# The handover from attention to the feed-forward layer in an 8-core transformer block: last pair's copies and stores, weight mixing, weight loads

### What is the reference?

```python
# x (4, 1024, 512) float32; 16 heads of 32; hidden layer of 2048
x = layernorm(x + attention(x, w_qkv, w_out))    # causal, softmax over keys, then @ w_out
x = layernorm(x + ffn(x))
# ffn:
x = fwht(x * SU_ug) / 64                         # Walsh-Hadamard transform over 512
x_up   = x @ W_up.T   * (Wscale_ug[:2048] * 64)
x_gate = x @ W_gate.T * (Wscale_ug[2048:] * 64)
x = silu(x_gate) * x_up
x = fwht(x * SU_dp) / 64                         # over 2048
x = x @ W_down.T * (Wscale_dp * 64)
```

### What was edited?

In the loop the last pair's two heads are copied from PSUM by two engines, the even head by ScalarE and the odd one by VectorE, and the two rows of sums are stored ahead of the two heads; the reciprocal waits for the sums alone, the normalisation for the heads. VectorE mixes weight tile 0 before that copy instead of between the residual's low parts and the normalisation, and tile 1 behind the first layernorm instead of ahead of its statistics; ScalarE makes tile 1's high part behind the transform's high parts. All four low parts of the residual come behind the last reciprocal, and GpSimd makes weight tile 0's low part ahead of the first two low parts of the down weight's rotation. TensorE adds all four residuals before the last products of the output weight. Three loads, two quarters of the down weight and the output weight, are issued at tiles 6, 11 and 16 of the attention loop instead of ahead of it.

```diff
--- before.py
+++ after.py
@@ -283,6 +283,7 @@
         v_done = sem("v_copied")
         pv_done, o_read = sem("pv_done"), sem("o_read")
         o_st = [sem(f"o_stored{s}") for s in range(4)]
+        last_out, last_sums = sem("last_odd_head_read"), sem("last_sums_stored")
         inverse_done = sem("inverse_done")
         inverse_ld = [sem(f"inverse_ld{s}") for s in range(2)]
         half_normed, o_hi_done, o_split = sem("half_normalised"), sem("o_hi"), sem("o_split")
@@ -411,11 +412,17 @@
                     if row0 == 0 and kt >= 2:
                         sp.wait_ge(o_split_early, kt - 1)
                         sp.wait_ge(inverse_ld[kt % 2], 16 * (kt // 2))
+                    if pair == PAIRED - 1:
+                        sp.wait_ge(last_out, 1)
+                        for one in range(2):
+                            sp.dma_start(sum_cols[1][(row0 + one) * DH:(row0 + one + 1) * DH, :],
+                                         o_out[1][one * ODD_HEAD + DH:one * ODD_HEAD + VW, :]).then_inc(last_sums, 16)
                     for one in range(2):
                         dst = slice((row0 + one) * DH, (row0 + one + 1) * DH)
                         first = one * ODD_HEAD
-                        sp.dma_start(sum_cols[kt % 2][dst, :],
-                                     o_out[pair % 2][first + DH:first + VW, :]).then_inc(o_st[pair % 4], 16)
+                        if pair < PAIRED - 1:
+                            sp.dma_start(sum_cols[kt % 2][dst, :],
+                                         o_out[pair % 2][first + DH:first + VW, :]).then_inc(o_st[pair % 4], 16)
                         sp.dma_start(o_half[kt % 2][dst, :],
                                      o_out[pair % 2][first:first + DH, :]).then_inc(o_st[pair % 4], 16)
 
@@ -446,14 +453,9 @@
                     sp.dma_start(k_dram[:, m * P:(m + 1) * P, :].rearrange("c p n -> p c n"),
                                  words(stage_k[m]).rearrange("p c b o g -> p c (b o g)")).then_inc(k_staged[m], 16)
                 load_max(0)
-                for i in range(2):
-                    sp.dma_start(wd_raw[i], io["wd"][i]).then_inc(wd_ld[i], 16)
+                sp.dma_start(wd_raw[0], io["wd"][0]).then_inc(wd_ld[0], 16)
                 load_max(1)
                 staged_wait(sp, q_staged[2:] + k_staged[2:])
-                sp.wait_ge(bf_done, BUTTERFLY)
-                sp.dma_start(wd_raw[3], io["wd"][3]).then_inc(wd_ld[3], 16)
-                sp.wait_ge(consts_done, 1)
-                sp.dma_start(wo_raw, io["wout"]).then_inc(wo_ld, 16)
 
                 def load_wug(f):
                     if f >= 2:
@@ -473,6 +475,14 @@
                         sp.wait_ge(s_full, g)
                         for row in range(3):
                             load_pair(pair + PAIRS, row)
+                    if g == PER_PAIR + 1:
+                        sp.dma_start(wd_raw[1], io["wd"][1]).then_inc(wd_ld[1], 16)
+                    if g == 2 * PER_PAIR + 1:
+                        sp.wait_ge(bf_done, BUTTERFLY)
+                        sp.dma_start(wd_raw[3], io["wd"][3]).then_inc(wd_ld[3], 16)
+                    if g == 3 * PER_PAIR + 1:
+                        sp.wait_ge(consts_done, 1)
+                        sp.dma_start(wo_raw, io["wout"]).then_inc(wo_ld, 16)
                     for kt in range(3):
                         if inverse_at(kt) + 1 == g:
                             load_inverse(kt)
@@ -561,9 +571,9 @@
                     nc.gpsimd.tensor_tensor(four(rot_part[1][r % 2]), rot_in(r),
                                             four(words(rot_part[0][r % 2])), ALU.subtract).then_inc(rot_split, 1)
 
+                low_wug(0)
                 for r in rots_at(0):
                     low_rot(r)
-                low_wug(0)
                 low_wug(1)
                 for f in range(FT):
                     if f + WUG_AHEAD < FT:
@@ -643,7 +653,9 @@
                         act.wait_ge(wo_ld, 16)
                         act.wait_ge(s_full, last_tile(H - 5) + 1)
                         nc.scalar.copy(wo[0][:, k, :], wo_raw[:, k, :]).then_inc(wo_hi, 1)
-                pair_out(PAIRED - 1)
+                act.wait_ge(pv_done, NT)
+                act.wait_ge(o_st[1], 128)
+                nc.scalar.copy(o_out[1][0:VW, :], psum[0:VW, OUT_BANKS[1] * BANK:OUT_BANKS[1] * BANK + QN]).then_inc(o_read, 1)
                 o_high(2)
                 act.wait_ge(res_ld, 16)
                 for t in range(TT):
@@ -666,7 +678,6 @@
                         act.wait_ge(rows_read, AT[("inverse", 3, 0)] + 1)
                     nc.scalar.copy(o_part[0][:, KT - 1, cols], o_half[1][:, cols]).then_inc(o_hi_done, 1)
                 high_wug(0)
-                high_wug(1)
                 act.wait_ge(small_ld, 64)
                 act.wait_ge(scales_done, 4)
 
@@ -688,6 +699,7 @@
                 for n, k in enumerate(BLOCKS):
                     act.wait_ge(xt_full, n + 1)
                     nc.scalar.copy(xt[0][:, k, :], bank(k)).then_inc(xt_hi, 1)
+                high_wug(1)
                 load_table(ACT.Silu)
 
                 def high_h(f):
@@ -770,8 +782,11 @@
                                         ALU.mult).then_inc(scales_done, 1)
 
                 def inverse(kt):
-                    for pair in (2 * kt, 2 * kt + 1):
-                        dve.wait_ge(o_st[pair % 4], 64 * (pair // 4 + 1))
+                    dve.wait_ge(o_st[2 * kt % 4], 64 * (kt // 2 + 1))
+                    if kt < KT - 1:
+                        dve.wait_ge(o_st[(2 * kt + 1) % 4], 64 * (kt // 2 + 1))
+                    else:
+                        dve.wait_ge(last_sums, 32)
                     nc.vector.reciprocal(sum_cols[kt % 2], sum_cols[kt % 2]).then_inc(inverse_done, 1)
 
                 def row_item(n):
@@ -833,8 +848,6 @@
                         dve.wait_ge(wo_hi, k + 1)
                         nc.vector.tensor_tensor(wo[1][:, k, :], wo_raw[:, k, :], words(wo[0][:, k, :]),
                                                 ALU.subtract).then_inc(wo_done, 1)
-                row_item(AT[("inverse", 2, 0)])
-                o_low(2)
                 def mix(f):
 
                     dve.wait_ge(wug_ld[f % 2], 16 * (f // 2 + 1))
@@ -844,19 +857,26 @@
                     for col, op in enumerate((ALU.add, ALU.subtract)):
                         nc.vector.tensor_tensor(dst[:, :, :, col], src[:, :, :, 0], src[:, :, :, 1], op).then_inc(mix_done, 1)
 
+                row_item(AT[("inverse", 2, 0)])
+                dve.wait_ge(pv_done, NT - LAG)
+                mix(0)
+                dve.wait_ge(pv_done, NT)
+                dve.wait_ge(o_st[1], 128)
+                odd = slice(ODD_HEAD, ODD_HEAD + VW)
+                nc.vector.tensor_copy(o_out[1][odd, :], psum[odd, OUT_BANKS[1] * BANK:OUT_BANKS[1] * BANK + QN]
+                                      ).then_inc(last_out, 1)
+                o_low(2)
                 def residual_low(t):
                     dve.wait_ge(res_hi, t + 1)
                     nc.vector.tensor_tensor(x_res[1][:, t, :], x_own[:, t, :], words(x_res[0][:, t, :]),
                                             ALU.subtract).then_inc(res_done, 1)
 
-                residual_low(0)
                 inverse(3)
-                for t in range(1, TT):
+                for t in range(TT):
                     residual_low(t)
-                dve.wait_ge(pv_done, NT)
-                mix(0)
                 n = AT[("inverse", 3, 0)]
                 dve.wait_ge(rows_full, n + 1)
+                dve.wait_ge(o_st[3], 96)
                 for half, done_sem in enumerate((half_normed, rows_read)):
                     cols = slice(half * QN // 2, (half + 1) * QN // 2)
                     nc.vector.tensor_tensor(o_half[1][:, cols], o_half[1][:, cols], bank(ROW_BANKS[n % 2])[:, cols],
@@ -866,7 +886,6 @@
                     dve.wait_ge(o_hi_done, KT + half)
                     nc.vector.tensor_tensor(o_part[1][:, KT - 1, cols], o_half[1][:, cols],
                                             words(o_part[0][:, KT - 1, cols]), ALU.subtract).then_inc(o_split, 1)
-                mix(1)
 
                 def inverse_std(t):
                     dve.wait_ge(std_done, t + 1)
@@ -887,6 +906,7 @@
                     if t > 0:
                         inverse_std(t - 1)
                 inverse_std(TT - 1)
+                mix(1)
                 for n, k in enumerate(BLOCKS):
                     dve.wait_ge(xs_hi, n + 1)
                     nc.vector.scalar_tensor_tensor(xs[1][:, k, :], bank(TURN_BANKS[k]), su_ug[:, k:k + 1],
@@ -1108,19 +1128,19 @@
                         if k == KT - 2 and t == TT - 2:
                             row_item(AT[("inverse", 3, 0)])
 
+                for t in range(TT):
+                    pe.wait_ge(res_done, t + 1)
+                    for part in range(2):
+                        nc.tensor.matmul(bank(t), eye_r[:, :], x_res[part][:, t, :], start=False, stop=False)
```

(8 more changed lines are left out.)

### Where does the old version spend its time?

The page is one execution under the profiler, slowest core; times in us unless marked ns, Lnnn a source line. Parts: engine busy times, 40 slices in busy tenths (PEclk is TensorE's granted clock), DMA queues, the critical chain, the costliest instruction groups (busy, mean ns, idle before and its releaser), DMA issues.

```text
span 326.5 us, 4326 instructions; the slowest of 8 cores (322.3 to 326.9 us)
## 1 busy us (share of the span) xinstructions
PE 311.9 (96%) x1581; PEld 230.5 (71%) x1581; DVE 178.1 (55%) x368; ACT 141.1 (43%) x209; POOL 177.9 (54%) x89
## 2 busy tenths in 40 slices
PE   4899999999999999999997999999999999999993
PEld 1688888876565555555665888888888888888882
DVE  0743616788666656662297777465564552322265
ACT  2235621215545545578648564545435444122210
POOL 4616299939999999991045075674665750000000
PEclk9699999999999999999999999999999999999998
DMA  5969999998735670132321042321311000000002
GB/s 66 294 168 210 397 216 222 263 276 295 199 87 113 133 157 18 26 123 83 97 66 65 23 164 73 112 83 64 128 67 64 0 2 0 0 2 1 1 32 96
DMA packets 14829, 36.63 MB, mean 112 GB/s; under 512 B 3844, under 2 KB 4696, under 8 KB 13784
## 3 DMA queue, kind: packets, MB, share of 16 engines
q1 hardware_dynamic: 14808, 36.36, 40.3%
HBM read 26.80 MB, written 5.24 MB: 98 GB/s over the span
## 4 chain that ended last, share of the span: by engine, by line
PE 86%; DVE 7%; DMA 3%; ACT 1%; SPq 1%; issue 1%; DVEq 0%
PE psum L1168 27%; PE psum L1075 11%; PE psum L1193 11%; PE psum L1004 8%; PE psum L971 7%; PE psum L1033 7%; PE psum L1057 6%; PE psum L1030 3%; DMA raw<-in_wqkv 2%; PE psum L1155 2%; PE psum L1061 1%; PE psum L1138 1%; DVE x_own_res_lo L849 1%; PE psum L995 1%; DVE stats L884 1%; DVE wug_mixed L845 1%
## 5 line engine op out<-in xcount | busy, mean ns | idle before, releaser
L1168 PE MATMUL psum<-xt,wug_part 128*128 128x512 f32 x384 | 90.1, 390 | 0.0
L1168 PEld LDWEIGHTS psum<-xt,wug_part 128*128 128x128 f32 x384 | 72.1, 188 | 15.6
L555 POOL TENSOR_TENSOR wug_part<-wug_mixed,wug_part 128x1024 fp32r<-128x1024 f32 x16 | 39.2, 2455 | 45.0 <-ACT wug_part L627 45.0
L634 ACT ACTIVATE probs<-psum 128x1024 f32<-128x1024 f32 (+1 forms) x40 | 37.6, 940 | 34.8 <-PE psum L1061 34.6
L797 DVE CUSTOM_DVE_ANT_0 masked_rows<-psum,row_mask 128x256 f32<-128x256 f32 (+1 forms) x64 | 34.2, 557 | 17.5 <-PE psum L1004 16.3
L1193 PE MATMUL psum<-wd_hi,h_part 128*128 128x512 f32 (+1 forms) x136 | 39.9, 376 | 0.0
L1075 PE MATMUL psum<-probs,v_all 128*33 128x512 f32 (+7 forms) x256 | 38.4, 413 | 0.0
L1004 PE MATMUL psum<-k_stacks,q_stacks 96*128 96x512 f32 (+1 forms) x96 | 36.9, 413 | 0.1
L845 DVE TENSOR_TENSOR wug_mixed<-wug_raw 128x512 f32<-128x512 f32 x32 | 30.6, 999 | 0.3 <-POOL wug_part L555 0.3
L910 DVE SCALAR_TENSOR_TENSOR hidden<-psum,ws_ug,silu 128x512 f32<-128x512 f32 x16 | 12.0, 752 | 34.3 <-PE psum L1168 32.8
L561 POOL TENSOR_TENSOR rot_part<-wd_raw,rot_part 128x512 fp32r<-128x512 f32 x16 | 21.1, 1320 | 15.2 <-ACT rot_part L656 15.2
(11 more groups left out here) (112 smaller groups left out, 423.6 us busy)
## 6 DMA issues: line engine op xcount, KB each, us to landing
wug_raw<-in_wug SPq DMA_DIRECT2D x16, 512.0 KB, 3.4
wd_raw<-in_wd SPq DMA_DIRECT2D x4, 1024.0 KB, 10.9
q_stacks<-q_parts SPq DMA_DIRECT2D x24, 128.0 KB, 3.8
k_stacks<-stage_k SPq DMA_DIRECT2D x24, 128.0 KB, 3.8
k_stacks<-k_parts SPq DMA_DIRECT2D x12, 256.0 KB, 5.0
q_parts<-stage_q SPq DMA_DIRECT2D x4, 512.0 KB, 11.0
k_parts<-stage_k SPq DMA_DIRECT2D x2, 1024.0 KB, 8.4
raw<-in_wqkv SPq DMA_DIRECT2D x7, 256.0 KB, 7.5
```

The lines of the kernel that those rows point to most:

```text
L555: nc.gpsimd.tensor_tensor(wug[f % 3][1], mixed_of(f), words(wug[f % 3][0]), ALU.subtract).then_inc(wug_done, 1)
L634: nc.scalar.activation(probs[g % NP][:, 0:n], bank(2 * (g % 2), n), ACT.Exp, scale=SCALE).then_inc(exp_done, 1)
L1168: mm = nc.tensor.matmul(bank(banks[f % 2]), wug[f % 3][wp][:, which, k, :], xt[xp][:, k, :], start=n == 0 and x == 0, stop=n == KT - 1 and ...
```

### How fast was the old version?

| | before |
|---|---|
| time, median of 3 runs | 328.85 us (328.05 to 330.11) |
| the profiled execution's own time | 329.61 us |
| its slowest core's span | 326.9 us (the page shows a core of 326.5) |
| PE busy, share of the span | 311.9 us (96%) |
| DVE | 178.1 us (55%) |
| POOL | 177.9 us (54%) |
| ACT | 141.1 us (43%) |
| PE's share of the chain that ended last | 86% |

### What did the forecast say?

Between attention and feed-forward, VectorE and the stores were taken to bound the kernel, TensorE before and behind. Statistics starting 0.8 us earlier made the sum -0.8 us, with loads at nothing: 328.0 us, range 326.3 to 329.6.

### Did it help?

The kernel now needs 0.59% more time.

| | before | after |
|---|---|---|
| time, median of 20 runs each | 330.11 us | 333.46 us |
| ratio after to before | | 1.0059 (95% interval 1.0034 to 1.0085) |
| span of the slowest core in the profiled execution | 326.9 us | 331.0 us |
| PE busy on that page | 311.9 us | 318.3 us |
| PE's share of the chain that ended last | 86% | 80% |

The change made the kernel slower by 0.6%, about 1.9 us. The ratio leaves out the slow runs, eight of the 20 after the change; as a long wait in the loop can by itself make a run count as slow, 0.6% may be a little low.

A forecast was written before the change was run, and what follows sets the result against it.

The forecast's parts named there:

- the move of the three weight loads: Loads of 1024 KB, 10.9 us to landing, move to later tiles; TensorE shows no wait there, so nothing either side.
- its strongest way to slower: Attention: moved loads collide with head-pair reloads or hold up GpSimd's butterflies; 3 to 4 us stall, about 332 us.
- Its other way to slower: Attention: the moved loads hold up GpSimd's butterflies; same 3 to 4 us stall as colliding with the reloads.
- the sum: Total over the stretch between the last attention products and the feed-forward matmuls: -0.8 us.
- the sums of the probabilities: Last pair copied on two engines, sums stored first: last store lands some 2 us earlier for the reciprocal.
- the inverse: After 33 output products of 0.235 us, TensorE takes up the inverse at 166.4; earlier reciprocal worth about 0.35 us.
- the terms: From the inverse: 1.1, three products 0.7, eight residual matmuls 1.9; last products start about 170.1 instead of 170.30.
- the second mixing of weights: No longer in front of the layernorm's statistics, which begin near 170.95 instead of 171.79: 0.8 us earlier.
- The mixing: Second weight mixing, behind the first layernorm: fits where VectorE waits for the transposed rows.

### Why was the prediction wrong?

The prediction was 328.0 us, 0.8 us faster than the 328.85 us known then, with a range of 326.3 to 329.6; the kernel became slower by 0.6% (ratio 1.0059, 1.0034 to 1.0085), with medians of 333.46 against 330.11 us.

**The main cause.** Two of the three weight loads that moved into the attention loop, 1024 KB each, are issued 0.47 us behind the reload of a head pair's q and k rows, the fifth pair's and the sixth's. The reload's last piece takes 6.7 to 8.5 us to land on the cores that then wait over 1 us, against 4.8 to 6.4 us on all cores before, and TensorE stands still for k rows, in total for 3.8 us on the core with the longest waits. The attention loop (from the first product of probabilities and v to the last) grew from a mean of 81.4 to 83.5 us over the cores, on the worst to 86.1 us. With these two loads moved alone, in the kernel before, the time was 1.0087 (1.0041 to 1.0133) and the mean loop 83.5 us; with all three put back and the rest of the change kept it was 0.9999 (0.9962 to 1.0035). The third load, the output weight's, is harmless where it went: moved alone, 0.9976 (0.9940 to 1.0013) and a mean loop of 81.3 us. With all three issued two tiles later the fifth pair's last piece landed in 4.8 to 5.8 us again, and the reloads that now came just behind a load were late instead (1.0229, 1.0139 to 1.0319).

The transfers overlap: in the 6 us behind the issue of the reload's last piece core 3's DMA engines were busy 0.89 and 0.97 of the time, against 0.74 and 0.77 before. The Trainium skill, "DMA: Bandwidth & Descriptors", section "Issuing engines are not separate DMA queues", says that all DMAs run on the same 16 engines and interleave. This agrees with a reload that was issued 0.47 us ahead of the load and still landed only after 6.85 and 8.48 us.

**The step that failed.** The prediction put the move of the three weight loads at nothing: "TensorE shows no wait for data there, so I put nothing on either side." That was read from one core, the slowest of the profile, and it has no such wait. Other cores of the same trace have one: 1.12 us on core 4,

```profile
PE psum L1004 <- DMA k_stacks<-k_parts: 1.1, 1, 1.1
```

0.78 on core 1 and 0.19 on core 0. Nor did the cores without a wait have time to spare. From the landing of a reload's last piece to the first product that reads it, the kernel before had 0.14 to 0.31 us for the fifth pair and 0.13 to 0.70 for the sixth, over all eight cores; where TensorE had been waiting this gap is 0.13 or 0.14 us. For the seventh pair, behind whose reload the harmless third load went, it was 2.0 to 2.9 us, for the eighth 4.7 to 5.5. So the trace before showed the place that had room and the two that had next to none. That no wait is seen says that a transfer is in time, not by how much. The prediction did name this collision as its strongest way to slower, 3 to 4 us, but gave slower by over 1% only 0.06; on the four cores hit hardest the loop grew by 2.8 to 4.7 us. Its other way to slower, a hold-up of GpSimd's butterflies on the down weight, did not come: TensorE waited for GpSimd on no core in the loop.

**A cost that was not in the sum: the clock behind a wait.** On core 4 the granted clock fell from 1.00 to 0.50, from the 2.4 to the 1.2 GHz level, when TensorE resumed after standing still for 1.98 us, and eight products that take 1.06 us at 1.00 took 1.92; it was back at 1.00 by 97 us. The loop there grew by 4.0 us for a wait of 2.0. Core 3 waited 2.4 us at the longest and kept 1.00, so not every such wait costs this. The Trainium skill, "TensorE: Matmul & The Clock Gate", section "Part 1: The HAM clock gate (the "warmup" mystery)", describes a gate that halves the clock and is released by activity. The two levels (1.92 against 1.06 us) and the return under load agree with it.

The slowest core of the profiled execution, core 6, is not a clean case of the main cause. Of its extra 4.7 us only 1.1 were waits for k rows; the rest goes with a granted clock of 0.52 between 75 and 85 us, after a wait of 1.67 us for its first row maxima ahead of the loop. That wait is not the change's: with the loads put back two cores waited 1.17 and 1.45 us there.

**The handover: right in direction, less than half in size.** The handover runs from the last product of probabilities and v to the first gate product. It was to give 0.8 us and gives 0.34 (23.39 to 23.05 us on five cores, and 23.05 on all eight with the loads put back).
- That the sums of the probabilities would be ready some 2 us earlier was right: on core 0 they are sent off 3.53 instead of 5.54 us behind the first output product.
- That the inverse (the matmul that spreads the inverted sums) would start 0.35 us earlier for it was not: on core 5, the core that the prediction read, it starts 7.70 us behind the first output product in both kernels, on core 0 7.70 instead of 7.78. TensorE's own 33 output products set that start in both kernels. At 0.235 us each they fill 7.76 us and end at 166.8 in the trace that was read, not at 166.4 as the sum had it.
- From the inverse on the terms held: 3.7 us to the last output products predicted, 3.72 measured. Since the inverse did not come earlier, these last products start 0.17 us later than before (11.42 instead of 11.25 us behind the first, on both cores) instead of 0.2 us earlier.
- The layernorm's statistics, which the second mixing of weights no longer precedes, gain 0.34 us. The mixing runs in 1.28 us where VectorE had waited, as predicted, and the later statistics keep their pace.

**What stays open.** Some cores were spared: on cores 0, 2 and 7 the same load stood behind the fifth pair's reload, and its last piece still landed in 5.1 to 5.4 us. On core 0 the DMA engines moved 261 GB/s in the 6 us from its issue, on core 3 213, both nearly busy throughout (1.02 and 0.89). Why they were quicker on some cores is not shown, and no run separates the core's DMA engines from the memory behind them.

In the profiled execution three cores had a handover of 23.8 to 23.9 us, with a granted clock that fell to between 0.50 and 0.55 (on core 2 from 171 to 174 us) where the others keep 1.00. TensorE now waits longer for the first normalised tile, 0.96 against 0.46 us on core 0, which might be the reason: with the new order four of 24 cores in three profiles had such a handover (three here, none with the loads put back, one with them two tiles later), with the old order, in three profiles too, none of 24. That was not tested by itself, and where it happens it takes back more than the 0.34 us.

### What carries over to other kernels?

A bulk load right behind a small load that somebody needs soon is not free, even though it is issued after it. Compare the small load's landing with the moment it is used, on every core, and look for a place where that margin is larger; here a margin of 2 us was enough for a 1024 KB load and one of 0.1 to 0.7 us was not. An absence of waits on one core is no margin. Where work moves off a chain, price the next thing on the chain first: here TensorE's 33 products ended within 0.08 us of the start that was to come earlier.

### What did the hardware show that was not expected?

- Issue order did not protect a transfer: a 256 KB reload piece issued 0.47 us ahead of a 1024 KB load landed after 6.85 and 8.48 us, on the same core 5.60 and 6.21 before. Reloads issued behind such a load made TensorE wait up to 3.25 us, and a 4 KB transfer of row maxima behind one of them up to 3.07 us.
- A wait of 2 us can cost 4: at a granted clock of 0.50 the products behind it took 1.92 us instead of 1.06. It happened on some cores and not on others with waits as long.
